# A six-stage decoder on one core: the gated network's last product taken in two fp16 terms, and the work around the last attention projection reordered

## What was changed

The fold of stage E's weights is issued in two halves, one before and one after the last projection. Layer norm of batch 2 comes after the sums of batch 3's projection on VectorE. The split of x is made batch by batch, and for batches 2 and 3 ScalarE writes its upper term. In stage C the batch-3 work, the turn and the key rotation come at later steps m. The gated values are written to a rotating fp32 buffer `hraw` (four of 128x512); ScalarE copies them to fp16 (upper term) and GpSimd subtracts (lower term). `mm(i)` then takes 16 fp16 matmuls of 256 columns, two for each inner block, in place of 8 fp32 ones. So that fp16 holds them, the gated values are scaled by one factor derived from the weights' scales early in stage A, with one more partition reduction on GpSimd.

```diff
-        hT = big[:, 0:8192].rearrange("p (c n) -> p c n", c=NIC)
+        hT = big[:, 0:8192].bitcast(F16).rearrange("p (s c n) -> p s c n", s=2, c=NIC)
-        wdn = att[:, 4096:6144].rearrange("p (c n) -> p c n", c=NIC)
+        wdn = att[:, 4096:5120].bitcast(F16).rearrange("p (c n) -> p c n", c=NIC)
+        hraw = [rope_t[:, i * 512:(i + 1) * 512] for i in range(4)]
...
             output(ROUNDS - 1, 1)
             fold_tok_pe(pe)
             ctx_pe(pe, 2, 1)
+            fold_u_pe(pe, 0)
             mix_pe(pe, 3, 0)
             mix_pe(pe, 3, 1)
-            fold_u_pe(pe)
+            fold_u_pe(pe, 1)
...
+                if t in (12, 16):
+                    bound_h_dve(dve, t // 4 - 3)
...
             ctx_dve(dve, 2, 1)
-            split_x_dve(dve, 0)
-            ctx_norm_dve(dve, 2, 0)
-            ctx_norm_dve(dve, 2, 1)
+            for b in (0, 1):
+                split_hi_dve(dve, b)
+                split_lo_dve(dve, b)
...
         def stage_c_pe(pe):
-            pe.wait_ge(S["f_us"], 5)
...
                 if c == 0:
-                    pe.wait_ge(S["c_x"], 2 * n + 2)
+                    pe.wait_ge(S["c_x"], 2 * n + 4)
+                if m < 3:
+                    pe.wait_ge(S["f_us"], (2, 3, 5)[m])
...
                 if m == 1:
                     norm_turn_pe(pe, 2)
+                if m == 2:
                     quant_x_pe(pe, 3)
-                if m == 2:
+                if m == 3:
                     ctx_pe(pe, 3, 0)
                     ctx_pe(pe, 3, 1)
-                if m == 5:
+                if m == 6:
                     norm_turn_pe(pe, 3)
-                if 6 <= m < 10:
-                    key_rope_pe(pe, (m - 6) // 2, m % 2)
+                if 9 <= m < 13:
+                    key_rope_pe(pe, (m - 9) // 2, (m - 9) % 2)
...
-                for c in range(NIC):
-                    ins = pe.matmul(out, hT[:, c, i * P:(i + 1) * P], wdn[:, c, :], start=(c == 0), stop=(c == NIC - 1))
+                pe.wait_ge(S["c_lo"], NIC if i < 4 else 2 * NIC)
+                for c in range(2 * NIC):
+                    ins = pe.matmul(out, hT[:, c // NIC, c % NIC, i * P:(i + 1) * P], wdn[:, c % NIC, :],
+                                    start=(c == 0), stop=(c == 2 * NIC - 1))
...
         def stage_c_act(act):
+            def upper(m):
+                act.wait_ge(S["c_h"], m + 1)
+                act.copy(hT[:, 0, m % NIC, (m // NIC) * 512:(m // NIC) * 512 + 512], hraw[m % 4]).then_inc(S["c_hi"], 1)
...
+        def stage_c_pool(pool):
+            for m in range(2 * NIC):
+                if m == 2:
+                    ctx_pool(pool, 3, 0)
+                    ctx_pool(pool, 3, 1)
+                pool.wait_ge(S["c_hi"], m + 1)
+                c = slice((m // NIC) * 512, (m // NIC) * 512 + 512)
+                pool.tensor_tensor(hT[:, 1, m % NIC, c], hraw[m % 4], hT[:, 0, m % NIC, c], ALU.subtract).then_inc(S["c_lo"], 1)
...
         def stage_c_dve(dve):
             mix_dve(dve, 3)
+            ctx_norm_dve(dve, 2, 0)
+            ctx_norm_dve(dve, 2, 1)
             mix_norm_dve(dve, 3)
...
             def gated(m):
                 dve.wait_ge(S["c_sg"], m + 1)
+                if m >= 4:
+                    dve.wait_ge(S["c_lo"], m - 3)
-                dve.scalar_tensor_tensor(hT[:, m % NIC, (m // NIC) * 512:(m // NIC) * 512 + 512], bank[2 * (m % 3) + 1][:, :],
+                dve.scalar_tensor_tensor(hraw[m % 4], bank[2 * (m % 3) + 1][:, :],
                                          sup[:, m % NIC:m % NIC + 1], sg[:, m % 2, :], ALU.mult, ALU.mult).then_inc(S["c_h"], 1)
```

More of the change, by code:

```diff
@@ L134, in decoder @@
         sdn = sb("sdn", [P, D])
+        hsc = sb("hsc", [P, NIC + 4])
         wD = [sb(f"wD{i}", [P, 3, KD, P]) for i in range(2)]
@@ L220, in decoder @@
                   "f_kv f_kr f_krs f_tok f_a f_as f_u f_us f_act "
-                  "q_am q_ar q_dve q_done q_t q_ts "
+                  "q_am q_ar v_sc q_done q_t q_ts "
                   "a_v a_vs a_pj a_qk a_init a_s a_mx a_mt a_aug a_t a_ex a_o a_os a_c a_ot "
                   "b_dve b_v b_q b_t b_ts b_mm b_sc "
-                  "c_w c_x c_mm c_sg c_h "
+                  "c_w c_x c_mm c_sg c_h c_hi c_lo "
                   "d_pj d_evA d_evB d_s d_mx d_ex d_n d_nd d_tr d_pt d_pv d_z "
@@ L344, in fold_tok_pe, with fold_u_pe @@
             ins.then_inc(S["f_tok"], 1)
-        def fold_u_pe(pe):
+        def fold_u_pe(pe, half):
             pe.wait_ge(S["f_as"], 2)
-            for p in range(PAIRS):
+            for p in range(4 * half, 4 * half + 4):
                 b = (1, 2, 4, 5)[p // 2]
@@ L456, in scale_w_dve @@
             dve.wait_ge(S["q_ar"], 1)
[L457 to L463, removed]
+            dve.tensor_scalar(safew[:, :], amwall[:, :], 1e-6, None, ALU.max).then_inc(S["v_sc"], 1)
+            dve.wait_ge(S["v_sc"], 1)
+            dve.reciprocal(recw[:, :], safew[:, :]).then_inc(S["v_sc"], 1)
+            dve.tensor_scalar(sclw[:, :], safew[:, :], 1.0 / FP8_MAX, None, ALU.mult).then_inc(S["v_sc"], 1)
+            dve.wait_ge(S["v_sc"], 3)
+            dve.tensor_scalar(mulw[:, :], recw[:, :], FP8_MAX, None, ALU.mult).then_inc(S["v_sc"], 1)
+            dve.wait_ge(S["v_sc"], 4)
         def quant_w_dve(dve):
@@ L869, in attn0_pool @@
             pool.wait_ge(S["k_neg"], 1)
+            pool.wait_ge(S["v_sc"], 6)
+            pool.partition_all_reduce(hsc[:, NIC + 1:NIC + 2], hsc[:, NIC:NIC + 1], P,
+                                      bass.bass_isa.ReduceOp.max).then_inc(S["q_ar"], 1)
             for b in range(BATCH):
@@ L875, in attn0_pool @@
                     mul_x(pool, b).then_inc(S["b_v"], 1)
-                for j in range(2):
+                for j in range(2 if b < BATCH - 1 else 0):
                     ctx_pool(pool, b, j)
@@ L1088, in norm_turn_act, with split_hi_dve, split_lo_dve @@
             act.wait_ge(tails["B"]["tr"], b + 1)
[L1089 to L1096, removed]
+            c, turned = slice(2 * b * P, (2 * b + 2) * P), turn_bank(b).rearrange("p (k n) -> p k n", k=KD)
+            ins = act.copy(xT[:, :, c], turned)
+            if b >= 2:
+                ins = act.copy(xsplit[:, 0, :, c], turned)
+            ins.then_inc(tails["B"]["xt"], 1)
+        def split_hi_dve(dve, b):
+            c = slice(b * SEQ, (b + 1) * SEQ)
+            dve.wait_ge(tails["B"]["xt"], b + 1)
+            if b == 0:
                 dve.wait_ge(S["a_o"], 2 * ROUNDS - 1)
             dve.tensor_copy(xsplit[:, 0, :, c], xT[:, :, c]).then_inc(S["c_x"], 1)
-            dve.wait_ge(S["c_x"], 2 * n + 1)
+            dve.wait_ge(S["c_x"], 2 * b + 1)
+        def split_lo_dve(dve, b):
+            c = slice(b * SEQ, (b + 1) * SEQ)
+            if b >= 2:
+                dve.wait_ge(tails["B"]["xt"], b + 1)
             dve.tensor_tensor(xsplit[:, 1, :, c], xT[:, :, c], xsplit[:, 0, :, c], ALU.subtract).then_inc(S["c_x"], 1)
         def stage_c_pe(pe):
-            pe.wait_ge(S["f_us"], 5)
             pe.wait_ge(S["c_w"], 4)
@@ L1155, in stage_c_act @@
                                scale=sgate[:, m % NIC:m % NIC + 1]).then_inc(S["c_sg"], 1)
+                if m >= 1:
+                    upper(m - 1)
                 if m == 1:
                     norm_turn_act(act, 2)
+                if m == 2:
                     quant_x_act(act, 3)
-                if m == 2:
+                if m == 3:
                     ctx_act(act, 3, 0)
                     ctx_act(act, 3, 1)
-                if m == 5:
+                if m == 6:
                     norm_turn_act(act, 3)
@@ L1165, in stage_c_act, with bound_h_dve @@
                     widen(act, 4 + (m - 9) // 2)
+            upper(2 * NIC - 1)
             tail_act(act, "C")
+        def stage_c_pool(pool):
+            for m in range(2 * NIC):
+                if m == 2:
+                    ctx_pool(pool, 3, 0)
[3 more added lines that the diff above has]
+                pool.tensor_tensor(hT[:, 1, m % NIC, c], hraw[m % 4], hT[:, 0, m % NIC, c], ALU.subtract).then_inc(S["c_lo"], 1)
+        def bound_h_dve(dve, part):
+            q, prod, worst = S["v_sc"], hsc[:, 0:NIC], hsc[:, NIC:NIC + 1]
+            if part == 0:
+                dve.wait_ge(S["ld_C"], 16 * N_LDC)
+                dve.tensor_tensor(prod, sgate[:, :], sup[:, :], ALU.mult).then_inc(q, 1)
+                dve.wait_ge(q, 5)
+                dve.tensor_reduce(worst, prod, AX.X, ALU.max, apply_absolute_value=True).then_inc(q, 1)
+            else:
+                safe, rec = hsc[:, NIC + 2:NIC + 3], hsc[:, NIC + 3:NIC + 4]
+                dve.wait_ge(S["q_ar"], 2)
+                dve.tensor_scalar(safe, hsc[:, NIC + 1:NIC + 2], 1.0e-30, None, ALU.max).then_inc(q, 1)
+                dve.wait_ge(q, 7)
+                dve.reciprocal(rec, safe).then_inc(q, 1)
+                dve.tensor_scalar(sdn[:, :], sdn[:, :], safe, 2.0 ** 15, ALU.mult, ALU.mult).then_inc(q, 1)
+                dve.wait_ge(q, 9)
```

(21 more changed lines are left out.)

## The program it belongs to

```python
x = ln(x + L0_attn(x))        # stage A: differential attention, 16 heads of 16
x = ln(x + L0_xattn(x, ctx))  # stage B: fp8-rounded batched product, one batch of 256 tokens at a time
x = ln(x + L0_ffn(x))         # stage C: the gated network
x = ln(x + L1_attn(x)); x = ln(x + L1_xattn(x, ctx)); x = ln(x + L1_ffn(x))   # stages D, E, F

def L0_ffn(x, w_gate, w_up, w_down, s_gate, s_up, s_down):   # x is 1024 tokens x 256, INTER = 1024
    gate = silu((x @ w_gate.astype(x.dtype)) * s_gate)       # the three weights are int8
    up = (x @ w_up.astype(x.dtype)) * s_up
    return ((gate * up) @ w_down.astype(x.dtype)) * s_down
```

## Where the time went without the edit

| | before |
|---|---|
| median of three runs | 912.92 us |
| profiled execution, its own time | 913.09 us |
| its span | 911.3 us |
| TensorE matmul busy | 860.9 us (94%) |
| VectorE busy | 573.9 us (63%) |
| ScalarE busy | 411.8 us (45%) |
| GpSimd busy | 136.3 us (15%) |
| chain that ended last, TensorE's and VectorE's shares | 79% and 15% |

### One profiled run, no edit

How to read it: one execution, slowest core, us unless ns; L and a number is a source line. 1 busy time by engine, 2 the same in 40 slices (tenths; PEclk the granted TensorE clock), 3 DMA queues, 4 the chain that set the end, 5 groups by cost and what they waited for, 6 DMA issues and landing times.

```text
span 911.3 us, 14768 instructions
## 1 busy us (share of the span) xinstructions
PE 860.9 (94%) x4976; PEld 581.8 (64%) x4976; DVE 573.9 (63%) x1936; ACT 411.8 (45%) x1031; POOL 136.3 (15%) x189
## 2 busy tenths in 40 slices
PE   5799989898899999999999999999999999999996
PEld 4454545455467777877877877886666666774553
DVE  4589797987755444544445455115988888456675
ACT  2366565745331444444444444003787778222221
POOL 1000112111003910000000000110444433110001
PEclk9899999998999999999999999999999999999997
DMA  9500000000030010010010000003000000000000
GB/s 332 206 2 2 1 2 1 1 1 25 0 128 1 18 36 18 17 35 17 17 35 17 17 17 0 1 1 116 1 1 0 0 0 0 1 1 1 12 13 23
DMA packets 8639, 25.44 MB, mean 28 GB/s; under 512 B 1841, under 2 KB 4273, under 8 KB 7697
## 3 DMA queue, kind: packets, MB, share of 16 engines
q1 hardware_dynamic: 8592, 24.83, 7.7%
HBM read 23.78 MB, written 1.05 MB: 27 GB/s over the span
## 4 chain that ended last, share of the span: by engine, by line
PE 79%; DVE 15%; issue 2%; ACT 2%; DMA 1%; SPq 0%; POOL 0%; DVEq 0%; POOLq 0%; ACTq 0%
PE bank L1215 12%; PE bank L1699 8%; PE bank L1221 6%; PE bank L1265 6%; PE bank L1441 5%; PE bank L558 5%; DVE rope_t L770 4%; PE bank L1514 3%; PE bank L1498 3%; PE bank L1141 3%; PE bank L1253 3%; PE bank L1507 3%; PE bank L1239 3%; PE bank L1428 2%; PE bank L1245 2%
## 5 line engine op out<-in xcount | busy, mean ns | idle before, releaser
L1215 PE MATMUL bank<-xT,wD 128*128 128x512 f32 x256 | 120.1, 593 | 1.1 <-ACT att L1312 1.1
L770 DVE TENSOR_REDUCE rope_t<-bank 128x2 f32<-128x512 f32 x128 | 83.3, 685 | 30.9 <-PE bank L550 30.6
L725 ACT ACTIVATE att<-bank 128x1024 f32<-128x1024 f32 x64 | 65.5, 1024 | 68.0 <-PE bank L558 68.0
L1379 DVE COPY big<-bank 128x256 f32 (+1 forms) x64 | 27.2, 425 | 103.3 <-PE bank L1254 103.2
L1319 ACT ACTIVATE E<-E,nmax 128x128 f32<-128x128 f32 (+1 forms) x128 | 57.1, 447 | 77.5 <-DVE nmax L1362 77.5
L298 POOL TENSOR_SCALAR vareps<-mv 128x1 f32<-128x1 f32 x32 | 8.8, 274 | 475.9 <-DVE mv L278 387.2
L1699 PE MATMUL bank<-big,xT 128*128 128x512 f32 x160 | 72.6, 596 | 0.0
L1215 PEld LDWEIGHTS bank<-xT,wD 128*128 128x128 f32 x256 | 46.2, 190 | 34.4 <-issue 31.6
L1441 PE MATMUL bank<-keys,att 128*128 128x256 f32 x256 | 66.0, 380 | 0.0
L1335 ACT COPY PT<-bank 128x384 f32<-128x384 f32 x64 | 30.5, 477 | 78.2 <-PE bank L1245 78.2
L558 PE MATMUL bank<-E,PT 32*128 32x256 f32 x352 | 51.9, 410 | 12.9 <-DVE rope_t L770 6.0
(11 more groups left out here) (243 smaller groups left out, 1863.7 us busy)
## 6 DMA issues: line engine op xcount, KB each, us to landing
wD<-in_wD SPq DMA_DIRECT2D x16, 384.0 KB, 3.0
big<-in_wF SPq DMA_DIRECT2D x1, 2560.0 KB, 9.3
big<-in_woE SPq DMA_DIRECT2D x1, 2048.0 KB, 16.3
woD<-in_woD SPq DMA_DIRECT2D x1, 2048.0 KB, 9.0
xT<-in_xT SPq DMA_DIRECT2D x1, 1024.0 KB, 4.9
keys<-in_wqk SPq DMA_DIRECT2D x1, 1024.0 KB, 6.9
woD<-in_ctxtok SPq DMA_DIRECT2D x2, 512.0 KB, 9.2
big<-in_ctxT SPq DMA_DIRECT2D x1, 1024.0 KB, 9.7
```

The source lines that it names most:

```text
L725: act.activation(et(r, kt)[:, pair * 1024:(pair + 1) * 1024], bank2[2][:, :], ACT.Exp).then_inc(S["a_ex"], 1)
L770: dve.tensor_reduce(mpad[r % 2][qt].rearrange("p (i d) -> p i d", d=HD0)[:, 2 * m:2 * m + 2, 0], bank[s_bank(n, jj)].rearrange("p (i n) -> ...
L1215: ins = pe.matmul(bk[:, :], wD[par][:, c % 2, k, :], xT[:, k, (c // 2) * 512:(c // 2) * 512 + 512], start=(k == 0), stop=(k == KD - 1))
```

## On the chip

Change in run time: -1.5%.

The changed kernel took 897.70 us, the median of four runs (897.16 to 899.77), beside 912.29 us for the kernel before (four runs, 910.29 to 913.16): ratio 0.9847, 95% interval 0.9823 to 0.9871, so faster by 1.5%. A second measurement, among the experiments, gave 0.9867 (0.9852 to 0.9882). The profiled execution took 897.26 us, its span is 895.5 us.

What follows compares the result with a forecast made beforehand. The prediction took TensorE to bound the kernel where the change acts, the down product being the largest term. It summed 13 + 5 - 1 - 0.5 to about 16.5 us saved, giving 896.5 us, 80% between 892.5 and 901.5.

Steps and rivals of the forecast that it cites:

- The down product: Gated network's last product: seven tile steps at 1.95 us in place of 3.67, first product 1.8 shorter, saving about 13 us.
- VectorE becomes an equal limit: Down products: VectorE's operations make 1.85 us a tile, about 1.95 with the gaps, equal to TensorE's limit.
- The projection's clock and the fold: Last projection: half the fold fills TensorE's 2.54 us gap, saving 1.8 behind; projection keeps its clock, ending 3.2 earlier; 5.0 together.
- New waits ... give back about 1: Network's first half: batch 3's rounding chain and the later turn bring waits that give back about 1 us.
- GpSimd's 1.1 us a step hides under TensorE's: Network's steps: the lower term costs GpSimd about 1.1 us, under TensorE's 1.75 us step, so it hides.
- The scale's operations in the attention: Attention: the scale's few operations cost about 0.5 us.
- The clock falling through the network: Network's 16 steps: new waits drop the clock, 28 us of matmuls double, time about 925 us; chance of slower 0.04.

## Review

### Why the prediction was right, and the term it mis-sized

**The down product, said to save about 13 us: right, 12.8, with a sum that was rounded down.** The main cause of the faster time is that the gated network's last product takes 16 fp16 matmuls of 256 columns a tile in place of 8 fp32 ones. The stretch from the first down product to stage D's first product fell from 28.95 to 16.13 us, by 12.8. With that product alone put back to fp32, and the new order kept, the stretch was 28.95 us again and the kernel took 909.05 us, 0.9969 of the time before, against 0.9847 and 0.9867 for the change in two measurements. In the Trainium skill, "FP8 and Floating Point Precision", section "TensorE Precision Notes", a true fp32 product is four passes through the array; the rows here agree, since 8 fp32 products take 3.46 us from start to start and 16 fp16 ones 1.74, four to one for each product. The prediction's own terms, seven steps at 1.95 us in place of 3.67 and 1.8 for the first product, add up to 13.8 and not 13; what was missing of 13.8 is mostly the step, which took 2.05 us.

**VectorE becomes an equal limit, 1.95 us a tile: nearly.** A tile's step measured 2.05 us. With half of the products taken out again the step fell to 1.77 us only, which is what VectorE's residual, statistics and norm need back to back; the prediction had added gaps to the 1.85 us of their lengths, but from start to start they overlap a little. So a tile's cost sat just above both floors: TensorE's products and turn take 1.95 us, VectorE waits 0.3 to 0.5 us for the product in every other step, and the steps alternate between 1.96 and 2.18 us. Halving the product again would be worth 1.6 us, not 6.5.

**The projection's clock and the fold, said to save 5.0 us: right in the traced executions, 5.5 us.** In the trace before, TensorE idled 2.54 us ahead of the last projection, which then ran at a granted clock of 0.50, the 1.2 GHz level of the two, for 6.7 us. With half of the weight fold in the gap, the idle is 0.66 us, the granted clock stays at 1.00 (2.4 GHz) and the projection takes 3.7 us. With the whole fold put back behind the projection, the gap of 2.54 us, the clock of 0.50 and a projection of 6.4 us returned in the traced execution. Of the 5.5 us, 3.0 are the projection's clock; the remaining 2.5 us are the half of the fold moved ahead, 1.8, and a wait of 0.7 for its copies that the staggered waits removed. Of the 4.4 us that putting the fold back costs, 1.7 come back in the stretch behind it, where batch 3's rounding has more of TensorE's work to hide behind.

How often the clock is lost at this gap stays open. With the whole fold behind the projection, two of four executions took 897.1 and 897.4 us at a granted clock of 0.992 over the whole execution, and two, one of them traced, 902.5 and 902.8 us at 0.987. And a gap of 2.60 us in front of the first turn after the down products, in the kernel with half of the products taken out, left the granted clock at 1.00. So the length of the gap does not decide alone, and the 3.0 us are what the traced execution shows, not a mean.

**"New waits ... give back about 1": the step that was mis-sized; it measured 4.0 us.** The stretch of the gating products grew from 35.62 to 39.61 us. The prediction put its 1 us on the new order. With the order kept and the two terms not made, the stretch was 35.73 us, only 0.1 over before: a wait of 1.0 us for VectorE's rounding came in, and one of 1.4 us for the key rotation went. The other 3.9 us come from making the two terms, which the prediction took to hide: it put GpSimd's lower term at nothing, and named no cost for ScalarE's upper term. Making them delays batch 3's chain in two ways:

- The copies' place in ScalarE's queue. The first fp16 copy of the gated values stands ahead of the copies of batch 2's turn and of batch 3's rounding, and waits 3.0 us for VectorE, which is still rounding batch 3. The copies behind it wait too, and TensorE idles 1.3 us for the rounding copy and later 1.35 us for the split of x behind the last turn. With the upper copies put behind those of the turns and the rounding in each step, and nothing else changed, the stretch was 36.94 us, and the kernel took 896.71 us where the changed one took 899.17 on the same chip. In the Trainium skill, "Perfetto Trace Analysis", section "Tensor Engine Instruction (MATMUL, LD_WEIGHTS)", ScalarE, VectorE and GpSimd are strict first-in, first-out; the trace agrees, with 3.0 us of idle while the turn's copies stood ready behind.
- GpSimd against VectorE. The prediction said that GpSimd's 1.1 us a step hides under TensorE's. It does, in GpSimd's own time, 1.17 us a step; but while it runs, some VectorE operations are held: a norm took 1.23 us in place of 0.44, a split of x 1.59 in place of 0.68. With the subtraction cut to 8 columns the stretch was 37.67 us, 1.9 shorter. VectorE's gating operation, which reads one operand from PSUM and one from SBUF, stayed at 0.75 us. In the Trainium skill, "SBUF — State Buffer", section "Who interferes with whom", the two engines share one port pair as an exclusive lock: a VectorE operation with two SBUF inputs contends with a GpSimd operation that reads SBUF, `tensor_scalar` can when it runs in a mode that takes both of VectorE's ports, and an operation with at most one SBUF input outside such a mode does not. The trace agrees with the first and the last, by the split of x and the gating operation; the norm is a `tensor_scalar` from SBUF to SBUF and was held, but its mode does not stand in the trace.

The two do not add up: 2.7 and 1.9 us taken away one at a time are more than the 3.9 that both cost together, because they delay the same chain. With the upper copies moved, the split of x behind batch 3's turn took 0.76 us in place of 1.48, so that part of GpSimd's hold went with them.

**The scale's operations in the attention, said to cost 0.5 us: 0.7 to 1.0.** The attention's stretch after the start took 183.2 us in the one trace of the kernel before and 183.8 to 184.2 in the seven traces with the change's attention code, 183.9 in the changed kernel and 184.1 with the product back in fp32; TensorE's waits for VectorE's maxima rose from 7.4 to 8.4 us. No run took these operations away, so this is read from the traces only.

**The clock falling through the network, the way to end slower: did not happen.** The waits of 1.0 to 1.8 us between gating products left the granted clock at 1.00 in the windows from 215 to 240 us of the profiled execution.

The sum of the stretches, -5.5 + 4.0 - 12.8 + 0.7, is -13.6 us; the two ratios give -14.0 and -12.1. The forecast of -16.5 was too large by the 3 us of the missed waits, and by its own terms, 13.8 in place of 13, it would have been -17.3. The time of 897.7 us lay within the range because the range reached 5 us above the forecast, more than the missed 3, and not because that step was right. For the kernel with the fp32 product the stretches give about -4.5 us and the ratio -2.8 (-4.1 to -1.5); 0.4 us or more of that difference is not explained. Executions of the kernel before whose projection keeps its clock might explain it, but none was traced: the granted clock over a whole execution was 0.987 in the traced one and 0.985 to 0.990 in the seventeen of the two later occasions.

### What to carry to other kernels

When an operation is given to an engine that is mostly idle, its busy time is not its price: look at what stands behind it in that engine's queue while it waits for its input, and at which operations of the neighbouring engine share its path to SBUF. A copy that waits for a late producer belongs behind the copies that a critical chain needs. An idle gap of TensorE ahead of a long fp32 product can be worth filling with independent products for the clock alone (3.0 us of the 5.5 here, where the clock was lost); and when a product is made cheaper, the next engine in the loop (here VectorE, 1.77 us a tile) says how much of it can be had.

### What the runs showed of the hardware

- In the traces of both kernels that have it, the idle gap of 2.54 us ahead of the projection was followed by a granted clock of 0.50. Gaps of 0.66 us there, and of 1.0 to 1.85 us among the gating products, left it at 1.00, and so did one of 2.60 us behind the down products in another kernel. After the gap of 3.43 us near the end, the first 2 us of products had 0.50 in the trace before and 0.97 in the changed kernel's. So the clock can fall at one gap and stay at another that is as long.
- The time that VectorE is held by GpSimd stands inside the operation's own record (a norm of 0.44 us is shown as 1.23 us, busy), not as idle time with a releaser. TensorE's waits for them name VectorE's result and not GpSimd; only the longer record beside the other engine's row shows it.
